# Reordering side work between TensorE's products in a two-MoE, one-retention block

**Profiler page.** The page is one execution under the profiler, slowest core; times in us unless marked ns, Lnnn a source line. Parts: engine busy times, 40 slices in busy tenths (PEclk is TensorE's granted clock), DMA queues, the critical chain, the costliest instruction groups (busy, mean ns, idle before and its releaser), DMA issues.

```text
span 464.9 us, 8557 instructions
## 1 busy us (share of the span) xinstructions
PE 441.9 (95%) x2800; PEld 371.6 (80%) x2800; DVE 283.5 (61%) x531; ACT 209.6 (45%) x387; POOL 177.8 (38%) x173
## 2 busy tenths in 40 slices
PE   6999999999999999999889998797999999999995
PEld 2688888888888896677678886675888888888885
DVE  5664855555565588867876775654655555555544
ACT  3684343344344323453366666535433434433421
POOL 5224622122233125678688684422222212212210
PEclk8899999999999999999999999999999999999999
DMA  8305433345643210000003232230525234234302
GB/s 249 108 28 163 118 125 109 99 133 155 209 143 95 47 45 3 1 1 2 1 1 88 73 91 72 71 90 0 177 87 147 90 90 135 91 100 133 100 7 90
DMA packets 46666, 41.47 MB, mean 89 GB/s; under 512 B 4320, under 2 KB 37360, under 8 KB 46640
## 3 DMA queue, kind: packets, MB, share of 16 engines
q1 hardware_dynamic: 46336, 40.92, 29.2%
q10 hardware_dynamic: 304, 0.21, 0.2%
HBM read 39.94 MB, written 1.18 MB: 88 GB/s over the span
## 4 chain that ended last, share of the span: by engine, by line
PE 82%; DVE 8%; POOL 4%; ACT 3%; issue 2%; DMA 1%; DVEq 0%; ACTq 0%; POOLq 0%
PE ps L451 26%; PE ps L453 25%; PE ps L455 25%; DVE y L1113 1%; POOL f L1547 1%; PE ps L733 1%; PE ps L476 1%; DVE stats L1103 1%; DVE hid L1175 1%; PE ps L764 1%; DVE hT_lo L1184 1%; ACT hT_hi L911 1%; DMA x<-in_x 1%; DVE yT_lo L1128 1%; ACT L919 1%
## 5 line engine op out<-in xcount | busy, mean ns | idle before, releaser
L451 PE MATMUL ps<-yT_hi,gu_hi 128*128 128x512 f32 x304 | 121.8, 401 | 0.0
L453 PE MATMUL ps<-yT_hi,gu_lo 128*128 128x512 f32 x304 | 120.7, 397 | 0.0
L455 PE MATMUL ps<-yT_lo,gu_hi 128*128 128x512 f32 x304 | 120.5, 396 | 0.0
L1184 DVE TENSOR_TENSOR hT_lo<-hid,hT_hi 128x512 fp32r<-128x512 f32 x72 | 65.7, 912 | 72.0 <-ACT hT_hi L911 72.0
L451 PE MATMUL ps<-d_hi,hT_hi 128*128 128x256 f32 x336 | 95.7, 285 | 4.5 <-POOL d_lo L1482 2.7
L453 PE MATMUL ps<-d_hi,hT_lo 128*128 128x256 f32 x336 | 95.0, 283 | 0.0
L455 PE MATMUL ps<-d_lo,hT_hi 128*128 128x256 f32 x336 | 94.9, 283 | 0.0
L1482 POOL TENSOR_TENSOR d_lo<-raw_d,d_hi 128x256 fp32r<-128x256 f32 x50 | 42.3, 847 | 118.9 <-ACT d_hi L880 118.9
L1474 POOL TENSOR_TENSOR gu_lo<-raw_gu,gu_hi 128x512 fp32r<-128x512 f32 x34 | 45.1, 1327 | 86.8 <-ACT gu_hi L874 86.6
L1172 DVE TENSOR_TENSOR sw<-sg,bc 128x512 f32<-128x512 f32 x64 | 46.4, 725 | 43.5 <-ACT sg L890 43.4
L890 ACT ACTIVATE sg<-ps 128x512 f32<-128x512 f32 x72 | 43.0, 597 | 63.3 <-PE ps L455 61.4
(11 more groups left out here) (152 smaller groups left out, 538.3 us busy)
## 6 DMA issues: line engine op xcount, KB each, us to landing
bc<-comb_T SPq DMA_DIRECT2D x64, 256.0 KB, 3.5
raw_gu<-in_Wg SPq DMA_DIRECT2D x32, 128.0 KB, 2.8
raw_gu<-in_Wu SPq DMA_DIRECT2D x32, 128.0 KB, 2.7
raw_d<-in_Wd SPq DMA_DIRECT2D x32, 128.0 KB, 2.0
raw_gu<-in_fc_w SPq DMA_DIRECT2D x16, 128.0 KB, 2.1
raw_d<-in_fc_w SPq DMA_DIRECT2D x16, 128.0 KB, 2.2
x<-in_x SPq DMA_DIRECT2D x4, 256.0 KB, 3.6
cos_t<-in_cos_t SPq DMA_DIRECT2D x4, 256.0 KB, 3.9
```

The source lines that it names most:

```text
L451: nc.tensor.matmul(dst, w_hi, m_hi, start=start, stop=False, skip_group_check=True)
L453: nc.tensor.matmul(dst, w_lo, m_hi, start=False, stop=False, skip_group_check=True)
L455: last = nc.tensor.matmul(dst, w_hi, m_lo, start=False, stop=stop, skip_group_check=True)
L1184: nc.vector.tensor_tensor(hT_lo[:, j, slot], hid[:, j], hT_hi[:, j, slot].bitcast(F32), ALU.subtract).then_inc(hlo_done, 1)
```

**Old kernel.**

| | us |
|---|---|
| median of 3 runs | 466.71 (465.95 to 466.81) |
| profiled execution, own time | 466.67 |
| its span in the trace | 464.9 |
| PE (TensorE) busy | 441.9 (95%) |
| DVE (VectorE) busy | 283.5 (61%) |
| ACT (ScalarE) busy | 209.6 (45%) |
| POOL (GpSimd) busy | 177.8 (38%) |
| mean granted TensorE clock | 0.993 of full |

**Reference program.**

```python
def ffn(hidden, gate_w, Wg, Wu, Wd, sWg, sWu, sWd):      # 16 experts, top 8, plus 2 shared slabs of 128
    h = hidden.reshape(-1, 256)
    shared = silu(h @ sWg) * (h @ sWu) @ sWd
    routing_weights = sigmoid(h @ gate_w.T)
    topk_w, topk_idx = top_k(routing_weights, 8)
    topk_w = topk_w / (sum(topk_w) + 1e-06) * 2.5
    comb = zeros((T, 16)).at[arange(T)[:, None], topk_idx].add(topk_w)
    eo = einsum('eti,eih->eth', silu(einsum('th,ehi->eti', h, Wg)) * einsum('th,ehi->eti', h, Wu), Wd)
    return shared + einsum('eth,te->th', eo, comb)

def attn(x, ...):                                        # retention with 16 heads of 16, then an MLP
    h = rms(x, retn_norm_w)
    q, k, v, g = h @ q_w, h @ k_w * scaling, h @ v_w, h @ g_w
    qk = einsum('bhsd,bhtd->bhst', theta_shift(q), theta_shift(k)) * mask
    qk = qk / clip(abs(sum(qk, -1)), 1.0)
    o = silu(g) * rms(einsum('bhst,bhtd->bhsd', qk, v))
    x = x + o @ out_w
    h = gelu(rms(x, final_norm_w) @ fc1_w + fc1_b)       # 256 -> 1024 -> 256
    return x + h @ fc2_w + fc2_b

x = x + 0.5 * ffn(layernorm(x), ...)
x = x + attn(layernorm(x), ...)
x = x + 0.5 * ffn(layernorm(x), ...)
```

**Change tried.** It changes the order of work, not what is computed:

- Start: GpSimd makes the first slab's lo parts after the first four tiles are normalised, the second's after the tokens' lo parts; TensorE runs products of zeros among and after the first transposes; the first half's routing weights are worked out one unit sooner.
- Retention: the second half's norm runs ahead of tile 0's masks, its transposes ahead of the output and score products of step 1; two `head_down` steps and the statistics of stage 2 go later.
- MLP: the sigmoid of the next block's first half moves into unit 13, the bias ahead of the routing weights, the next block's gate and up parts behind the last unit's work.
- Tail: the last unit runs in two pieces of 256 tokens.

```diff
+        PIECE = HALF // 2
+        LAST_UNIT = UNITS - 1
...
+            def zeros(*widths):
+                for n in widths:
+                    nc.tensor.matmul(ps[:, 0, 0:n], cos_t[:, 0, 0:P], cos_t[:, 0, 0:n], start=True, stop=True)
+
             def transpose_first_tokens():
                 for t in range(TH):
+                    if t == 2:
+                        zeros(D)
                     pe.wait_ge(y_done, t + 1)
...
+                zeros(2 * D, D)
...
+            def last_gate_up(piece):
+                n, j = LAST - 1, 1
+                pe.wait_ge(hid_done, up_unit_of(n, j, 1, "moe1") - 1 + piece)
+                cols = slice(HALF + piece * PIECE, HALF + (piece + 1) * PIECE)
+                for m in range(2):
+                    for k in range(KD):
+                        last = three(ps[:, 2 * m + 1 - piece, 0:PIECE], gu_hi[:, j, m, k, :], gu_lo[:, j, m, k, :],
+                                     yT_hi[:, k, cols], yT_lo[:, k, cols], k == 0, k == KD - 1)
+                    last.then_inc(gu_done if m == 1 else g_done, 1)
+
+            def last_down(piece):
+                pe.wait_ge(hlo_done, LAST_UNIT + 1 + piece)
+                for t in range(2 * piece, 2 * piece + 2):
+                    cols = slice(t * P, (t + 1) * P)
+                    done = three(acc(TH + t), hT_hi[:, 1, 1, cols], hT_lo[:, 1, 1, cols],
+                                 d_hi[:, 1, :], d_lo[:, 1, :], False, True)
+                done.then_inc(down_done, 1)
...
+                    if part == "moe1" and place == "last" and (j, h) == (1, 1):
+                        last_gate_up(0)
+                        last_gate_up(1)
+                        down(n - 1, 0, 1, part)
+                        last_down(0)
+                        last_down(1)
+                        return
...
                     state_product(s)
+                    if s == 1:
+                        transpose_tokens(1, 1, banks=(3, 1))
                     if s >= 3:
                         out_project(s - 3)
                     if s < T - 1:
                         project(s + 1, "qk")
                     scores(s)
-                    if s == 1:
-                        transpose_tokens(1, 1, banks=(3, 1))
...
-            for _ in range(3):
-                nc.tensor.matmul(ps[:, 0, :], cos_t[:, 0, 0:P], cos_t[:, 0, :], start=True, stop=True)
+            zeros(2 * D, 2 * D, 2 * D)
...
                 if u < MLP - 2:
                     head_gate_up(n + 2, j, "fc")
-                    hidden_head()
-                else:
-                    hidden_head()
-                    head_gate_up(n + 2, j, "moe1")
+                hidden_head()
                 if u == FC + 4:
                     head_of_tokens(3, 0)
+                elif u == FC + 5:
+                    probabilities(1, 0)
                 if u >= 2:
                     head_down(n, j, "fc")
+                if u == MLP - 1:
+                    for j in range(2):
+                        head_gate_up(MOE + MLP + j, j, "moe1")
...
                     elif u == FC + 5:
-                        probabilities(1, 0)
                         keep_probabilities(1, 0)
...
+                    elif s in (2, 3):
+                        head_down(MOE + s - 2, s - 2, "fc")
...
-                    if s in (1, 2):
-                        head_down(MOE + s - 1, s - 1, "fc")
...
-                    dve.wait_ge(down_done, unit_of(n0 + count - 1, 1, 2 * i // TH, part) + 1)
+                    dve.wait_ge(down_done, unit_of(n0 + count - 1, 1, 2 * i // TH, part) + 1 + (part == "moe1" and i == 3))
...
                     if i == 1:
                         rest_of_tokens(3 * m, 1)
-                    elif i == 2:
                         combination(m, 0)
...
                 hidden_rest(13)
+                add_bias(1)
                 combination(1, 0)
                 hidden_rest(14)
                 hidden_rest(15)
-                add_bias(1)
...
-                    elif s == T - 2:
-                        statistics(2, z, of_half(0), added)
                     elif s == T - 1:
                         normalise(2, of_half(0), z, rms, False)
+                    if s == 0:
+                        normalise(1, of_half(1), x, rms, True)
                     mask_scores(s, 0)
                     mask_scores(s, 1)
                     if s >= 2:
                         scale_heads(s - 2)
                     mask_scores(s, 2)
                     mask_scores(s, 3)
-                    if s == 0:
-                        normalise(1, of_half(1), x, rms, True)
+                    if s == T - 2:
+                        statistics(2, z, of_half(0), added)
...
-                    rest_gate_up(MOE + u + 2, u % 2, part_of(MOE + u + 2))
+                    if u < MLP - 2:
+                        rest_gate_up(MOE + u + 2, u % 2, "fc")
...
+                for j in range(2):
+                    rest_gate_up(MOE + MLP + j, j, "moe1")
...
-            for j in range(2):
-                rest_gate_up(j, j, "moe0")
+
+            pool.wait_ge(y_done, TH)
+            rest_gate_up(0, 0, "moe0")
+            pool.wait_ge(ylo_done, KD)
+            rest_gate_up(1, 1, "moe0")
             inverse_root(0, of_half(1), "plain")
```

More of the change, by code:

```diff
@@ L204, in build @@
         LAST = MOE + MLP + MOE
+        UNITS = 4 * MOE + MLP
         def up_count(n, part):
@@ L880, in head_down, with last_unit @@
                 nc.scalar.activation(down_of(n, j)[0], raw_d[:, j], ACT.Copy).then_inc(dhi_done, 1)
+            def last_unit():
+                u = up_unit_of(LAST - 1, 1, 1, "moe1")
+                for piece in range(2):
+                    cols = slice(piece * PIECE, (piece + 1) * PIECE)
+                    act.wait_ge(g_done, u + 1 + piece)
+                    if piece == 0:
+                        act.wait_ge(hid_done, u - 1)
+                    nc.scalar.activation(sg[:, 1, cols], ps[:, 1 - piece, 0:PIECE], ACT.Silu).then_inc(act_done, 1)
+                for piece in range(2):
+                    cols = slice(piece * PIECE, (piece + 1) * PIECE)
+                    act.wait_ge(hid_done, u + 1 + piece)
+                    act.wait_ge(down_done, LAST_UNIT - 3)
+                    nc.scalar.activation(hT_hi[:, 1, 1, cols], hid[:, 1, cols], ACT.Copy).then_inc(hhi_done, 1)
             def slab_part(part, between):
@@ L885, in unit @@
                 def unit(n, j, h, place):
+                    if part == "moe1" and place == "last" and (j, h) == (1, 1):
+                        last_unit()
+                        return
                     q, u = unit_of(n, j, h, part), up_unit_of(n, j, h, part)
@@ L1152, in combination, with last_unit @@
                                                ALU.mult, ALU.mult).then_inc(comb_done, 1)
+            def last_unit():
+                u = up_unit_of(LAST - 1, 1, 1, "moe1")
+                dve.wait_ge(hlo_done, LAST_UNIT - 1)
+                for piece in range(2):
+                    cols = slice(piece * PIECE, (piece + 1) * PIECE)
+                    dve.wait_ge(act_done, LAST_UNIT + 1 + piece)
+                    dve.wait_ge(bc_in[1][1], E * 16)
+                    nc.vector.tensor_tensor(sw[:, 1, cols], sg[:, 1, cols], bc[:, 1, 1, cols], ALU.mult).then_inc(sw_done, 1)
+                    dve.wait_ge(sw_done, u + 1 + piece - 4 * SHARED)
+                    dve.wait_ge(gu_done, LAST_UNIT + 1 + piece)
+                    nc.vector.tensor_tensor(hid[:, 1, cols], sw[:, 1, cols], ps[:, 3 - piece, 0:PIECE], ALU.mult).then_inc(hid_done, 1)
+                for piece in range(2):
+                    cols = slice(piece * PIECE, (piece + 1) * PIECE)
+                    dve.wait_ge(hhi_done, LAST_UNIT + 1 + piece)
+                    nc.vector.tensor_tensor(hT_lo[:, 1, 1, cols], hid[:, 1, cols], hT_hi[:, 1, 1, cols].bitcast(F32),
+                                            ALU.subtract).then_inc(hlo_done, 1)
             def slab_part(part, between, first_half):
@@ L1427, in _ @@
             moe("moe1", after_pairs(T // 2), (lambda: moe_residual("moe1", [0]), lambda: moe_residual("moe1", [1]),
-                                              lambda: None, lambda: None))
+                                              lambda: None))
             moe_residual("moe1", [2, 3])
```

**Predicted.** TensorE was taken to bound the kernel nearly everywhere, busy 441.9 of 464.9 us. Gains of 3.2 + 2.4 + 0.4 + 1.0 + 1.2 = 8.2 us took 466.7 to 458.5 us, range 456.0 to 462.5.

**Effect.** Run time went down by 1.6%.

The changed kernel takes 458.00 us (median of 4 runs, 456.99 to 459.99) against 466.33 us (4 runs, 464.47 to 466.81) for the kernel before: recorded ratio 0.9843, 95% interval 0.9814 to 0.9872 (the two medians alone give 0.982). The forecast was 458.5 us. In the two later sets of runs the kernel before had medians of 465.19 us (7 runs) and 465.18 us (13 runs), so the gain is 7 to 8 us.

The account below looks back on a forecast made before the run.

Parts of the forecast that it names:

- Start: Start of the kernel: faster norm, 1.98 us, and clock kept up by zero products, some 1.5 us, counted as 3.2 us in all.
- the price of the moved routing weights: Start, in the strongest way to slower: routing weights ahead of the first hidden products land on the path, 2.1 us.
- The norm beside GpSimd: Start: holding GpSimd's first lo parts until the norm of the next two tiles is through gives back 1.98 us.
- The clock: Start: zero products fill TensorE's gaps; if they keep the clock up, about eight matmuls shrink by half, some 1.5 us.
- End of the MLP: End of the MLP: next block's gu_lo goes last, ending 2.4 of 2.7 us waiting for d_lo; sooner sigmoid gives 0.4 us.
- the sigmoid's term: End of the MLP: the sooner sigmoid shortens TensorE's 1.1 us wait for it by 0.4 us.
- Retention: Retention, 220 to 240 us: statistics behind the masks and second-half transposes ahead of the scores give 1.0 us.
- Tail: Tail: two pieces hide the 1.0 us wait for hT_lo, and one residual starts sooner, 1.2 us.

**Why the prediction was right in sum, and where its steps missed.**

The time came out as forecast (458.0 us for 458.5), because TensorE was the limit (95% busy before, 97% after) and the change takes waits of TensorE away in four places that add. In the profiled executions these are 2.4 us at the start (in good part clock that the kernel before lost there), 1.5 in the retention, 4.2 at the end of the MLP without a late load, and 1.7 in the tail. Of these 9.8 us a fallen clock in the last block took 1.6 back and a late load 1.2, which leaves the 7.0 us between the two spans. The main cause is the MLP's end, 4.2 us: TensorE no longer waits 2.7 us there for the lo part of the down weights (d_lo) and 1.1 us for the routing's sigmoid. With only the next block's gate and up parts put back ahead of the last down parts, TensorE waited 2.3 us for d_lo again, the MLP's last residual came 2.52 us later, and the kernel took 461.58 us instead of 458.00. With the retention's order and the whole last unit put back together it took 461.26 us. That the waits add was the main claim, and it held: 1.6 us lost in the retention was still 1.6 us at the end of the MLP.

The steps, one by one:

- **Start, predicted 3.2 us, kept 2.4.** The step that failed is the path behind the first logits: the prediction let the whole gain through to the retention, and named the price of the moved routing weights (2.1 us) only in the way to a slower kernel. TensorE was 3.41 us ahead at the first routing weights and 2.40 at the retention. VectorE worked them out (18.43 to 20.5 us) ahead of a hidden product, the sigmoid's table load came late behind it, and TensorE waited 0.31 and 0.44 us where it had not. With the held lo parts alone, in the kernel before, 2.20 us at the same place were still 2.24 us at the retention. But there the clock had fallen at the start (0.50 from 10 to 12 us), which leaves VectorE more time, and where the clock was full (mean 1.000) that kernel's spans were only about 1.0 us shorter than the kernel before's. So it stays open whether the place of the routing weights takes the 1.0 us or TensorE's earlier arrival at full clock.
- **The norm beside GpSimd, predicted 1.98 us: the mechanism held.** Two tiles take 0.73 us alone and 2.72 beside GpSimd's lo parts; the logits start 1.99 us sooner. What it is worth depends on how the two meet: with the lo parts put back in the changed kernel the norm took 1.72 us, and all behind it came 0.97 us later. The Trainium skill, "GPSIMD Engine Reference", section "Key points", says that GpSimd shares its SBUF interfaces with VectorE and contends with its two-port modes and its instructions with two SBUF inputs. The traces agree that the two slow each other: the norm is slowed 3.7 times, and the bias addition, with two SBUF inputs, took 2.31 us beside GpSimd's lo parts and 1.21 alone. Whether the norm ran in a two-port mode they do not show.
- **The clock, predicted 1.5 us: not in every execution.** In the profiled start before, the clock was at its lower level (1.2 GHz) from 10 to 14 us, and with the products of zeros in TensorE's gaps it was full (2.4 GHz) in all five traces that had them. From the first logits to the first routing weights TensorE took 1.42 us less, near the 1.5 forecast. But without them it fell in one kernel (0.50 from 10 to 12 us) and stayed in another, with the same 0.60 us of TensorE work in the 2 us ahead. The Trainium skill, "TensorE: Matmul & The Clock Gate", section "What's actually happening", calls it run-variable in one kernel how many products pass at the lower clock before the full one comes; these two traces, of two kernels with nearly the same start, fit that. So the 1.5 us is a gain of some executions, and the time of the kernel without the zeros (458.86 us) can't be told from the full change's. Executions tell the same: the kernel before has spans of 462.6 and 462.8 us at a mean clock of 1.000 and 464.9 at 0.993. The changed kernel's best two (454.9 us at 0.998) are 7.7 to 7.9 us below the former, of which the MLP, the retention and the tail make 7.4. So where no clock is lost the start is worth about 1 us or less, by an estimate from these spans.
- **End of the MLP, predicted 2.4 and 0.4 us: the sigmoid's term was too small.** The waits for d_lo fell from 2.7 us to none, and so did the one for the sigmoid of the routing (probT), 1.1 us. The sum gave the sooner sigmoid 0.4 us, which is no more than the length of the weight copy that stood ahead of it on ScalarE. That copy had itself waited 1.36 us for TensorE, and the sigmoid had waited with it. ScalarE before, and then after:

```profile
286.44 0.42 ACT L880 ACTIVATE d_hi<-raw_d 128x256 fp32r<-128x256 f32 x1 [1.36 <-PE ps L455]
286.87 1.28 ACT L919 ACT_TABLE_LOAD   x1
288.17 0.59 ACT L919 ACTIVATE probT<-ps 16x512 f32<-16x512 f32 x1
```

```profile
282.46 1.28 ACT L971 ACT_TABLE_LOAD   x1
283.75 0.59 ACT L971 ACTIVATE probT<-ps 16x512 f32<-16x512 f32 x1
284.25 0.40 ACT L915 ACTIVATE d_hi<-raw_d 128x256 fp32r<-128x256 f32 x1
```

  From the gelu ahead of them (283.56 us before, 280.93 after) to the sigmoid's end it is 5.20 us before and 3.41 after, 1.8 us sooner, which covers the whole wait. The full gain, as the trace of the change without the products of zeros shows it, is 4.2 us between the retention's last numerators and the last residual (51.4 us for 55.5). In the profiled execution of the full change it was 3.0: one load of MLP weights landed after 4.09 us (median 2.1), the chain of waits runs through it, and TensorE waited 1.4 us for y where the traces without the late load have 0.4.
- **Retention, predicted 1.0 us: 1.5.** Before any wait for o_n (the normed heads) TensorE had won 0.8 us more (205.49 us before, 202.32 after, for the same transposes), in the stretch where the second half's transposes now stand ahead of the scores. The wait for o_n then fell from 1.5 to 0.6 us, with the statistics behind the masks, and 1.05 us more were won there. The wait for the masked scores (att), a little later, grew from 0.7 to 1.0 us and gave 0.35 back. No run puts back one of these moves alone.
- **Tail, predicted 1.2 us: 1.7, from another wait than the one named.** The forecast took the 1.0 us wait for hT_lo in TensorE's rows of 226 to 330 us as the tail's. That one lies in the last block's beginning and stands in the changed kernel too. The tail's own, in the kernel before, is the only wait of TensorE from 330 us on, and it is gone after:

```profile
PE ps L451 <- DVE hT_lo L1184: 0.8, 1, 0.8
```

  With a full clock in both, the stretch from the last second-half routing weights to the end is 464.9 - 323.48 = 141.4 us before and 457.6 - 317.92 = 139.7 us in the kernel with only the next block's gate and up parts put back: that wait of 0.8 us, and the second residual and the store, which start sooner behind it. With the last unit whole again (and the retention as before) the same stretch took 143.0 us against 141.3, with a fallen clock in both: 1.7 us again.
- **Not foreseen: a clock lost in another place.** The wait of 2.43 us for the last block's second routing weights stands in both kernels. After it the clock fell in the profiled changed kernel, whose next products started 0.43 us apart, and not in the profiled kernel before (0.23). From these routing weights to the end it took 457.9 - 316.63 = 141.3 us, against 139.7 with a full clock in the kernel with only the next block's gate and up parts put back: 1.6 us.

That the time came within 0.5 us of the forecast is luck in part. The misses cancel: too much for the start and nothing for the second clock loss and the late load, too little for the sigmoid, the retention and the tail.

**What to carry to other kernels.**

Where one engine is the limit, list its waits by place and price each change by the wait that it ends; such gains add, but a piece of side work that is moved forward delays what it is moved ahead of, and that price belongs in the sum and not only among the risks. On an engine that makes operands for two consumers, first serve the one whose consumer comes next: two lo parts ahead of the last d_lo cost 2.5 us, behind it nothing. Keep VectorE work like this norm (0.73 us alone, 2.72 beside GpSimd) and this bias addition (1.21 and 2.31) out of GpSimd's busy stretches when its result is waited for.

**What the runs showed of the hardware that was not expected.**

The granted clock of the same kernel differs from execution to execution: the changed kernel's four had spans of 454.9, 454.9, 456.7 and 457.9 us at mean clocks of 0.998, 0.998, 0.995 and 0.996. Of the eight profiled kernels, five lost the clock behind the 2.43 us wait in the last block (windows of 5 us at 0.66 to 0.75), and three did not: the kernel before, the one with the held lo parts alone and the one with the next block's gate and up parts put back. These three are the ones that make those parts ahead of the last down parts, so the order at the end of the MLP may have a part in it; with one trace of each that is not shown. So a difference of 1 to 2 us between two kernels here is read from the place in the trace, not from three or four times. What decides in which executions the clock falls stays open.
